# One-time split of the down weights into DRAM, four streamed slots, Y of the second pair on VectorE, and a new order of gathers and first loads

**Trace summary.** How to read it: one execution, slowest core, us unless ns; L and a number is a source line. 1 busy time by engine, 2 the same in 40 slices (tenths; PEclk the granted TensorE clock), 3 DMA queues, 4 the chain that set the end, 5 groups by cost and what they waited for, 6 DMA issues and landing times.

```text
span 483.3 us, 7711 instructions
## 1 busy us (share of the span) xinstructions
PE 449.2 (93%) x2766; PEld 380.3 (79%) x2766; DVE 298.7 (62%) x534; ACT 197.9 (41%) x358; POOL 145.8 (30%) x189
## 2 busy tenths in 40 slices
PE   8998999899999999969899995998999999979995
PEld 7988899688888887747677884777888877779994
DVE  7941559667566655798845854454656464466665
ACT  1420234655545443763233453343545343344510
POOL 2110245762432240285431327142332014410000
PEclk9999999999999999998999998899999999989999
DMA  8969994612111221522484254341135139952222
GB/s 254 410 224 372 372 354 160 203 44 89 43 45 50 81 88 26 185 69 81 157 262 116 88 197 157 99 150 39 74 114 178 62 92 322 319 199 84 70 88 88
DMA packets 31512, 73.81 MB, mean 153 GB/s; under 512 B 3796, under 2 KB 8180, under 8 KB 30708
## 3 DMA queue, kind: packets, MB, share of 16 engines
q1 hardware_dynamic: 25204, 53.27, 32.1%
q0 software_dynamic: 5120, 17.83, 11.7%
q10 hardware_dynamic: 1152, 2.23, 1.2%
HBM read 66.81 MB, written 6.50 MB: 152 GB/s over the span
## 4 chain that ended last, share of the span: by engine, by line
PE 63%; DVE 14%; DMA 12%; issue 4%; ACT 2%; POOL 2%; POOLq 1%; SPq 0%; ACTq 0%; DVEq 0%
PE bk L1149 13%; PE bk L1150 12%; PE bk L1151 12%; PE bk L1349 8%; PE bk L1237 5%; DMA wd_raw<-wd 4%; PE bk L1238 4%; PE bk L1239 4%; PE bk L1079 3%; DMA mb<-aw_dram 3%; DVE ds_lo L510 2%; DMA stage<-wgu 2%; DVE hs_lo L516 2%; DVE y_lo L503 1%; DVE small L645 1%
## 5 line engine op out<-in xcount | busy, mean ns | idle before, releaser
L1149 PE MATMUL bk<-y_hi,w_hi 128*128 128x512 f32 x308 | 121.4, 394 | 3.1 <-ACT both_sb L876 1.6
L1150 PE MATMUL bk<-y_lo,w_hi 128*128 128x512 f32 x308 | 120.4, 391 | 0.0
L1151 PE MATMUL bk<-y_hi,w_lo 128*128 128x512 f32 x308 | 120.2, 390 | 0.0
L1237 PE MATMUL bk<-hs_hi,ds_hi 128*128 128x512 f32 (+1 forms) x220 | 79.5, 361 | 10.6 <-DVE hs_lo L516 9.4
L1238 PE MATMUL bk<-hs_lo,ds_hi 128*128 128x512 f32 (+1 forms) x220 | 77.8, 354 | 0.0
L1239 PE MATMUL bk<-hs_hi,ds_lo 128*128 128x512 f32 (+1 forms) x220 | 77.6, 353 | 0.0
L1149 PEld LDWEIGHTS bk<-y_hi,w_hi 128*128 128x128 f32 x308 | 58.1, 189 | 17.2 <-issue 5.4
L1151 PEld LDWEIGHTS bk<-y_hi,w_lo 128*128 128x128 f32 x308 | 58.1, 189 | 12.3
L1150 PEld LDWEIGHTS bk<-y_lo,w_hi 128*128 128x128 f32 x308 | 58.1, 189 | 11.7
L510 DVE TENSOR_TENSOR ds_lo<-wd_raw,ds_hi 128x512 fp32r<-128x512 f32 x44 | 35.5, 806 | 47.7 <-ACT ds_hi L862 47.7
L498 DVE TENSOR_TENSOR w_lo<-stage,w_hi 128x512 fp32r<-128x512 f32 (+1 forms) x44 | 29.4, 667 | 54.4 <-ACT w_hi L845 54.2
(11 more groups left out here) (115 smaller groups left out, 620.2 us busy)
## 6 DMA issues: line engine op xcount, KB each, us to landing
stage<-wgu SPq DMA_DIRECT2D x22, 512.0 KB, 3.3
wd_raw<-wd SPq DMA_DIRECT2D x44, 256.0 KB, 2.8
mb<-aw_dram POOLq DMA_DIRECT2D x40, 272.0 KB, 3.7
toep<-k_dram SPq DMA_DIRECT2D x16, 512.0 KB, 6.4
mby<-aw_dram POOLq DMA_DIRECT2D x24, 272.0 KB, 4.2
we_sb<-we SPq DMA_DIRECT2D x6, 1024.0 KB, 9.6
uy<-ut SPq DMA_DIRECT2D x4, 1024.0 KB, 9.1
x<-xt SPq DMA_DIRECT2D x4, 1024.0 KB, 5.3
```

The source lines that it names most:

```text
L1149: pe.matmul(bank[:, :], w_hi[:, f % 2, w, rows], y_hi[:, y, c, :], start=(start and c == 0), stop=False, skip_group_check=True)
L1150: pe.matmul(bank[:, :], w_hi[:, f % 2, w, rows], y_lo[:, y, c, :], start=False, stop=False, skip_group_check=True)
L1151: last = pe.matmul(bank[:, :], w_lo[:, f % 2, w, rows], y_hi[:, y, c, :], start=False, stop=(c == 1), skip_group_check=True)
L1237: pe.matmul(sums_, ds_hi[s][:, d], hs_hi[s][:, tok], start=start, stop=False, skip_group_check=True)
```

**Old kernel.**

| what | value |
|---|---|
| median of 3 runs | 483.76 us |
| the profiled execution, its own time / span | 485.18 us / 483.3 us |
| busy PE / DVE / ACT / POOL | 449.2 / 298.7 / 197.9 / 145.8 us |
| mean granted clock of TensorE | 0.986 |
| split of the down weights: DVE L510, ACT L862, 44 each | 35.5 us (mean 806 ns), 27.8 us (mean 631 ns) |
| landing of a load: `wd_raw` 256 KB / `stage` 512 KB / gather part 272 KB / `x` 1,024 KB | 2.8 / 3.3 / 3.7 / 5.3 us |
| start to start of matmuls in a down step (12 of them) | 203.03, 203.25, 203.48 us |
| bytes moved by DMA | 73.81 MB, mean 153 GB/s |

**Reference program.**

```python
# x: (64, 32, 512)
c = S4D(x, lengths)          # x masked; long convolution over 512 steps, one kernel per head (32); + D*x; masked
h = silu(c @ W_gate.T) * (c @ W_up.T)      # 512 -> 1376
x = x + h @ W_down.T                       # 1376 -> 512
base = x[b] @ weight[adapter_ids[b]].T     # 512x512, one of 8 per batch row
logits = base @ route_w.T                  # top-1 of 8 experts
wh = one_hot(top1) * top1_value * (base @ A.T)
x = x + (wh @ Bw) * 1.0
```

**Patch.** The raw down weights are loaded once, during the first gate-up stage, split there by ScalarE and VectorE, stored as high and low pairs in a new DRAM tensor `ds_dram`, and read back in each of the 44 steps (512 KB per step) into four slots; two of the slots share space with `stage`, one with the weights' low parts. Forming and splitting Y of the second pair goes to VectorE and ScalarE alone, spread over t = 0 and t = 1. A third gather buffer `mb2` is added, the gathers stand elsewhere in GpSimd's order, and in the last two down stages each waits for a step. In the prologue the first weight loads and splits come before or between the Toeplitz loads, the eighth adapter product is halved around the convolution, and 12 of the 16 convolution pairs run in a hardware loop. One product of the gate-up chunk changes places with its neighbour.

```diff
+        def ds_at(m):
+            d, j = divmod(m, 2 * F)
+            return j % 4, 16 * (d * (6 if j % 4 < 2 else 5) + j // 4 + 1)
...
@@ -333,6 +343,7 @@
             sp.wait_ge(k_ready, 2)
             sp.dma_start(k_dram[:, 0:P], zero[:, :]).then_inc(k_out, 16)
             sp.dma_start(k_dram[:, P:KROW].rearrange("h (a b) -> a h b", a=NA), k_sb[:, :, :]).then_inc(k_out, 16)
+            load_we(7)
             sp.wait_ge(k_out, 32)
...
-            def load_wd(m):
-                if m >= 2:
-                    sp.wait_ge(dslo_done, m - 1)
-                sp.dma_start(wd_raw[:, m % 2, :], wd[m % F]).then_inc(wd_in[m % 2], 16)
+            def load_wd(f):
+                if f >= 2:
+                    sp.wait_ge(wdlo_done, f - 1)
+                sp.dma_start(wd_raw[:, f % 2, :], wd[f]).then_inc(wd_in[f % 2], 16)
+
+            def store_wd(f):
+                sp.wait_ge(wdlo_done, f + 1)
+                sp.dma_start(ds_dram[f], wd_pair[:, :, :].rearrange("p i d -> p (i d)").bitcast(F32)).then_inc(ds_out, 16)
+
+            def load_ds(m):
+                d, j = divmod(m, 2 * F)
+                if j == 0 and d:
+                    left_step(sp, 2 * F - 1)
+                if j == 1:
+                    sp.wait_ge(p3_done, d * F + F - 1)
+                if j in (2, 3):
+                    sp.wait_ge(wlo_done, part_count(d, F - 1, PART_D))
+                if j >= 4:
+                    left_step(sp, m - 4)
+                if m < F:
+                    sp.wait_ge(ds_out, 16 * (m + 1))
+                slot, _ = ds_at(m)
+                sp.dma_start(ds[slot][:, :, :].rearrange("p i d -> p (i d)").bitcast(F32), ds_dram[m % F]).then_inc(ds_in[slot], 16)
...
-            for pair in range(4):
-                load_toep(pair)
+            load_toep(0)
+            load_toep(1)
+            load_w(0, 0)
+            load_toep(2)
+            load_toep(3)
             load_u(1)
+            load_w(0, 1)
             for pair in range(4, PAIRS):
                 load_toep(pair)
                 if pair in (5, 9):
                     load_u(pair // 4 + 1)
-                if pair == 11:
-                    load_we(7)
-                if pair == 12:
-                    load_w(0, 0)
-            load_w(0, 1)
             sp.dma_start(b2_raw[:, :], b2).then_inc(b2_in, 16)
+            load_w(0, 2)
+            load_w(0, 3)
             sp.wait_ge(conv_done, PAIRS)
...
             load_wd(0)
             load_wd(1)
-            load_w(1, 0)
-            load_w(1, 1)
-            for m in range(2, 2 * F):
-                load_wd(m)
-                if m == F + 1:
+            sp.wait_ge(aw_copied, E)
+            sp.dma_start(aw_dram[:, 4 * C * Z:E * C * Z], aw_sb[:, :, :, :].rearrange("p e c z -> p (e c z)")).then_inc(aw_out_late, 16)
+            for f in range(F):
+                if f == F - 1:
+                    load_ds(0)
+                    load_ds(2)
+                    load_ds(3)
+                store_wd(f)
+                if f + 2 < F:
...
+            for m in range(4, 2 * F):
+                load_ds(m)
+                if m == 2 * F - 3:
+                    load_w(1, 0)
+                if m == 2 * F - 2:
+                    load_w(1, 1)
+                if m == F + 7:
                     sp.wait_ge(ylo_done, Y1_ALL)
-                    sp.wait_ge(ylo_pool, 2 * len(Y_POOL))
                     load_x(1)
...
+            load_ds(2 * F)
+            load_ds(2 * F + 2)
+            load_ds(2 * F + 3)
+            load_ds(2 * F + 1)
...
+            for m in range(2 * F + 4, NT * F):
+                load_ds(m)
...
+        def dve_t(dve, d, q, block):
+
+            heads, n = y_heads(d, q), 16 * d + 4 * q
+            left, right, after = {Y_T1: (y_raw(d, None, heads), y_raw(d, Y_B11, heads), 0), Y_T2: (y_raw(d, Y_B22, heads), t_at(d, Y_T1), 1),
+                                  Y_T3: (y_raw(d, Y_B22, heads), y_raw(d, None, heads), 0), Y_T4: (y_raw(d, Y_B21, heads), t_at(d, Y_T2), 2)}[block]
+            if after:
+                dve.wait_ge(t_done, n + after)
+            dve.tensor_tensor(t_at(d, block), left, right, ALU.subtract).then_inc(t_done, 1)
+
+        def dve_split_wd(dve, f):
+            dve.wait_ge(wdhi_done, f + 1)
+            dve.tensor_tensor(wd_pair[:, 1, :], wd_raw[:, f % 2, :], wd_pair[:, 0, :].bitcast(F32), ALU.subtract).then_inc(wdlo_done, 1)
...
         def dve_split_step(dve, m):
             t, f = divmod(m, F)
             s = m % 2
-            dve.wait_ge(dshi_done, m + 1)
-            dve.tensor_tensor(ds_lo[s][:, :], wd_raw[:, s, :], ds_hi[s][:, :].bitcast(F32), ALU.subtract).then_inc(dslo_done, 1)
             dve.wait_ge(hshi_done, m + 1)
...
                 dve_split_step(dve, t * F + f)
                 if t % 2 and f in (1, 2):
                     dve_x1(dve, t - 1, f + 1)
-                if t == 0 and f >= 3:
-                    dve_split_y(dve, 1, (f - 3) // 4, (f - 3) % 4)
+                if t == 0:
+                    for i in range((f - 2) * 16 // 9, (f - 1) * 16 // 9):
+                        dve_y1(dve, i)
+                if t == 1 and f in (3, 5, 6, 7):
+                    for i in ((16, 17), None, (18, 19), (20,), (21,))[f - 3]:
+                        dve_y1(dve, i)
...
             for pair in range(PAIRS):
                 q, s = divmod(pair, 4)
                 dve.wait_ge(conv_done, pair + 1)
...
-                if pair == PAIRS - 2:
-                    dve_split_w(dve, 0, 0, PART_A)
-                    dve_split_w(dve, 0, 0, PART_C)
-            for i in range(len(Y_ORDER)):
-                dve_split_y(dve, 0, 3, i)
-            dve_split_w(dve, 0, 0, PART_B)
-            dve_split_w(dve, 0, 0, PART_D)
+                elif s:
+                    for part in ((PART_A,), (PART_C,), (PART_B, PART_D))[s - 1]:
+                        dve_split_w(dve, 0, 1, part)
+            dve.wait_ge(y_done, PAIRS)
+            dve.wait_ge(ylo_done, 3 * len(Y_ORDER))
+            ready = 0
+            for block, splits in ((Y_T1, 1), (Y_T2, 1), (Y_T3, 2), (Y_T4, 3)):
+                dve_t(dve, 0, 3, block)
+                for i in range(ready, ready + splits):
+                    dve_split_y(dve, 0, 3, i)
+                ready += splits
...
-            if d and f < 2:
-                act.wait_ge(chunk_done, C * (2 if part == PART_D or f == 1 else 1))
+            if d and f == 0:
+                act.wait_ge(p3_done, F)
+            elif d and f == 1:
+                act.wait_ge(chunk_done, C * 2)
...
-            gather(0, 0)
+                if q:
...
+                if f == 4:
+                    pool.wait_ge(ids_done, 1)
+                    for i in range(4):
+                        pool.wait_ge(aw_out[i], 16)
+                    pool.wait_ge(aw_out_late, 16)
+                    gather(0, 0)
+            pool.wait_ge(h_o_done, F)
+            gather(0, 1)
             pool.wait_ge(z_done, 1)
             gather(0, 2)
             pool.wait_ge(z_done, 2)
             gather(0, 3)
+            pool.wait_ge(ylo_done, Y1_ALL)
+            gather(1, 1)
             pool.wait_ge(z_done, 3)
             gather(1, 0)
-            for f in range(2, F):
...
+            for f in range(F):
                 blocks_of_w(1, f)
-                if f in (4, 5, 6):
-                    pool.wait_ge(z_done, G + f - 3)
-                    gather(1, f - 3)
...
             pool.wait_ge(p3_done, 2 * F)
-            for g in range(1, G):
-                gather(2, g)
-            for g in range(G - 1):
-                gather(3, g)
-            pool.wait_ge(h_o_done, 2 * F)
-            gather(3, G - 1)
+            gather(2, 1)
+            for m, t, g in ((3, 2, 2), (6, 2, 3), (F + 1, 3, 0), (F + 3, 3, 1), (F + 5, 3, 2), (F + 7, 3, 3)):
+                if (t, g) == (3, G - 1):
+                    pool.wait_ge(h_o_done, 2 * F)
+                left_step(pool, 2 * F + m)
+                gather(t, g)
...
-            return pe.matmul(sums_, ds_lo[s][:, d], hs_hi[s][:, tok], start=False, stop=stop, skip_group_check=True)
+            d, s, w = slice(c * P, (c + 1) * P), m % 2, ds[ds_at(m)[0]]
+            pe.matmul(sums_, w[:, 0, d], hs_hi[s][:, tok], start=start, stop=False, skip_group_check=True)
+            pe.matmul(sums_, w[:, 0, d], hs_lo[s][:, tok], start=False, stop=False, skip_group_check=True)
+            return pe.matmul(sums_, w[:, 1, d], hs_hi[s][:, tok], start=False, stop=stop, skip_group_check=True)
+
+        def pe_step_ready(pe, m):
+            slot, count = ds_at(m)
+            pe.wait_ge(ds_in[slot], count)
+            pe.wait_ge(hslo_done, m + 1)
...
             aw(5)
             aw(6)
 
+            aw(7, range(2))
+
             pe.wait_ge(k_ready, 2)
-            for pair in range(PAIRS):
-                s = pair % 4
-                pe.wait_ge(ut_in, 16 * (pair // 4 + 1))
-                pe.wait_ge(toep_in[s], 16 * (pair // 4 + 1))
-                if pair >= 4:
+            pe.wait_ge(ut_in, 16)
+
...
```

(83 more changed lines are left out.)

222 lines of the change are left out of this document (97 added, 125 removed).

**Estimate beforehand.** TensorE, busy 449 of 483 us, bounds the kernel, so only idle and slow-clock time can be won: 7 + 6 + 3.5 + 2 = 18.5 us, less new waits of 3 and 2, net 13.5: 470 us, between 462 and 480.

**After the run.** The kernel now needs 4.1% less time.

The changed kernel takes 464.64 us (median of 4 runs, 463.48 to 466.59) against 484.65 us of the kernel before on the same chip: a ratio of 0.9593, 95% interval 0.9544 to 0.9643. The profiled execution took 464.48 us, its span is 462.8 us.

The account below looks back on a forecast made before the run.

Parts of the forecast that it names:

- The late low part of the activations: Down stage t = 0: without GpSimd arithmetic and one weight split per step, 7 of TensorE's 9.4 us wait come back.
- The gathers: Gathers issued ahead of GpSimd's weight sums, with a third buffer, cost 2.5 us instead of 8.5: 6 us won.
- The clock: TensorE's clock falls to 0.89, 0.82 and 0.96 after idle stretches, costing 6 us; 3.5 us come back.
- The prologue: Some 3 us of waits beside the convolution; 2 us won.
- The new waits: Losses from fetching 512 KB per step: 3 us in t = 1 and 2 us in the last two down stages.
- 3 us at the end of t = 1: In t = 1 the load queue stops for Y and then a 1,024 KB load of x: 3 us lost.
- 2 us in the last two stages: Last two down stages: spread gathers meet the doubled weight stream, DMA engines already 0.76 busy: 2 us lost.

**Why the prediction was right in sum, and where its steps were not.**

The forecast was 470 us, 13.5 us won; the kernel took 464.64 us, 20.0 us won. The main cause is the one it gave first, idle time of TensorE: with the same 2,766 matmuls it was idle 34.1 us before and 19.1 after. Two waits make up most of it, against 5.5 us of new ones for the streamed weights: 9.4 us for the low part of the activations, gone since the down weights are split once and stream into four slots ahead of use, and 8.5 us for gathered adapter weights, gone with the new orders of loads and gathers. Put back, the split's work in each step (with part of Y's on GpSimd and the last gathers in a burst) brought the kernel to 475.51 us, and the old orders of loads and gathers to 471.55 us. But several steps of the forecast were off, and that their sum came within 6 us is in part luck: the prologue and the new waits at the end of t = 1 came out worse than forecast, the two old waits and the last two stages better. The first gate-up stage also became 2.7 us shorter, which the forecast did not have; two waits for ScalarE there, 1.5 and 0.8 us, are gone, and no run shows by which part of the change.

**The late low part of the activations.** The forecast was 7 us back of TensorE's 9.4 us wait, since GpSimd's arithmetic, which slows VectorE, and the weight split both left the steps; all 9.4 us went. The wait was put wholly into the stage t = 0; only 4.4 us of it lay there, 1.4 in t = 1 and 3.6 in the last two down stages. In t = 0 VectorE was indeed the limit (the kernel before; us, then PE, PEld, DVE, ACT, POOL, clock, DMA share, GB/s):

```profile
203.00:217.00 14.00, 10.60 (x45) 7.92 (x43) 14.00 (x11) 8.77 (x17) 11.39 (x7) 1.00 0.26 72
```

But not both causes had to go. With Y alone put back on GpSimd, VectorE's operations slowed from 0.69 to 1.77 us again, yet TensorE waited 0.8 us and the kernel took 464.33 us. With the work of the weight split put back into each step as well (and the last gathers in a burst, which alone cost nothing measurable), it waited 5.5 us and the kernel took 475.51 us. So splitting once is enough by itself, and the collision with GpSimd cost much only when VectorE had the split to do too. The reverse, Y off GpSimd with the split left in every step, was not run; VectorE would then have had nearly four operations of 0.69 us, some 2.6 us by estimate, in a step of 2.7 us, so whether that alone would have been enough stays open. The Trainium skill, "SBUF — State Buffer", section "Who interferes with whom", states that a VectorE instruction with two SBUF inputs contends with a GpSimd instruction that reads SBUF; the 0.69 and 1.77 us agree with that.

**The gathers.** The forecast was 6 us back of the 8.5 us that TensorE waited for gathered adapter weights, because the gathers left their place behind the weight sums in GpSimd's order, and by a third buffer. All 8.5 us went, 7.3 of them in the second gate-up stage, which shrank from 125.0 to 114.9 us, the largest gain of any stage. What the step left out is why the sums were late. The chain that ended last in the kernel before (start, us, what):

```profile
282.42 2.31 DMA out<-x
...
285.23 6.68 DMA stage<-wgu
291.99 1.21 POOL sums L1002
...
298.69 3.29 DMA mb<-aw_dram
```

A weight load stood behind four stores and a load of x in the load queue and took 6.68 us (median of such loads 3.3); its sums and the gather behind them followed. With the gathers put back behind the sums, but this queue as changed, the kernel took 463.55 us: with this queue, their place cost nothing. With the order of the load queue undone as well the same chain came back, the load took 7.55 us, TensorE waited 5.7 us, the clock fell to 0.84, and the kernel took 471.55 us. The chain began in the load queue; the gathers were its last link. The queue's order was not undone with the gathers left ahead of the sums, and the third buffer was in all of these runs, so whether what the forecast named would have been enough without the new queue order stays open.

**The clock.** The forecast was 3.5 us back. By the mean granted clock of the two profiled executions the loss fell from 6.8 us (0.986 of 483.3 us) to 3.7 us (0.992 of 462.8 us), 3.1 us back, near the forecast. But other executions of the kernel before had 0.981 to 0.993, and the four of the changed kernel 0.989 to 0.996, so one pair does not settle the size.

**The prologue.** The forecast was 2 us won; in the profiles the first gate-up matmul came 3.0 us later (82.6 to 85.6 us), with a wait of 2.5 us for a Toeplitz load, 1.4 us for Y and the clock at 0.96. This step failed in sign. With the eighth adapter matrix loaded late it came at 84.8, with the first weight loads in the second half of the convolution at 87.5, without the hardware loop at 83.8 us; other kernels with the very same prologue gave 83.5 to 85.8 us. None of the three parts is shown to be the cause; what is stays open.

**The new waits.** The forecast was 3 us at the end of t = 1, because the load queue stops for Y and then loads x, and 2 us in the last two stages. The first was 5.5 us, mis-sized since its cause was only half named. The stop for Y and x gave 3.1 us: the queue stood 7.1 us for Y, and the load of split weights behind that of x took 8.7 us to land. The other 2.4 us came from two loads of split weights that stood behind loads of weight chunks, which wait for a step not yet done. With the chunk loads put behind these, one wait of 3.7 us was left, the one behind x. With x loaded from ScalarE's queue instead, that one went and a wait of 5.9 us came for a load behind a weight chunk's. Each run took one cause away and left the other; the two stages became no shorter (75.4 and 75.6 us, against 74.3), and both changes together were not tried. The sizes vary too: kernels that left this queue as it was waited 1.7 to 6.9 us here, and the slowest of these loads took 8.4 to 8.8 us to land, at a DMA share of 0.87 to 0.88, so the traffic may have a part that these runs do not separate. The Trainium skill, "DMA: Bandwidth & Descriptors", section "Issuing engines are not separate DMA queues", says that DMAs of all issuing engines share the same 16 DMA engines; with x loaded from ScalarE's queue the share stayed at 0.87 (0.88 with SyncE's), which agrees.

The 2 us in the last two stages failed in sign: they had no wait for weights and became 7.4 us shorter. What the forecast missed is that the old loads were already late there. The chain that ended last in the kernel before, 398 to 428 us, runs mostly through loads of raw weights:

```profile
412.82 4.73 DMA wd_raw<-wd
...
418.30 0.70 DVE ds_lo L510
419.02 6.21 DMA wd_raw<-wd
...
428.12 0.36 PE bk L1237
```

A slot could be loaded again only when it was split, so a landing of 4.6 to 6.2 us and the two halves of the split, 0.64 and 0.70 us, set the pace: over 6 us for two steps in which TensorE has 5.4 us of matmuls. Spreading the gathers was not needed to end this (465.00 us with the burst). The lead of the loads was: with loads going out two steps ahead instead of four, and the burst, these stages took 102.9 us, not 83.2, and the kernel 483.17 us. The split's work put back without its loads cost 1.8 us there. How the 7.4 us divide between the two is not settled, since the old two-slot loading of raw weights was not put back as such.

**What to carry to other kernels.**

Work that every step repeats on the same data is worth taking out even when the engine's share of busy time is low (62% here) and the data then cost twice the bytes, provided the loads go out far enough ahead: in the last two stages a lead of four steps left no wait, where a lead of two gave the whole gain away. Follow a wait back to the queue in which it began before crediting the nearest reordering: undo each reordering alone, and then together. In a queue that issues in order, a load that waits for a late event holds back every load behind it.

**What the runs showed that was not expected.**

A load of 512 KB does not have one landing time. That of the split weights at the end of t = 1, in the kernel after (the tile's view, 225 to 265 us):

```profile
DMA to landing us min/median/max: 4.1/5.4/8.8
```

The forecast had used 3.3 us. And TensorE's waits for "issue", in which the profile shows nothing that it waits for, differ in the convolution: 1.4 us in the kernel before, none in the kernels with 12 of the 16 pairs in a hardware loop, 2.3 us when that loop was written out. Why is not shown. Such a label can also hide a cause: the 2.6 us of "issue" ahead of the second gate-up stage, in the kernel that loads the next weight chunks later, ended 1.0 us after VectorE had finished the late chunk.
